# Two GATv2 blocks and a GNN layer: TensorE centres the first norm while source rows are gathered, and setup loads, a table and a set of statistics move

## The chip, the cores and the metric

The kernel runs on one NeuronCore of one Trainium2 chip. Its engines run side by side, each with its own queue of instructions: TensorE (PE, its weight loads are PEld), VectorE (DVE), ScalarE (ACT), GpSimd (POOL) and SyncE (SP). TensorE multiplies from SBUF into PSUM; the transfers between HBM and SBUF are issued by SP, ScalarE and GpSimd and carried out by 16 DMA engines. The metric is the device time of one execution in microseconds (us), the median of several.

## The reference

A table x of N = 50,000 nodes by C = 64 channels, E = 25,000 edges whose targets `dst` are sorted, edge attributes of DE = 16 and of 64 channels, and H = 4 heads.

```python
h = jnp.maximum(_layernorm(x, axis=-1), 0.0)
x = x + _L0_gnn_ref(h, edge_index, edge_attr_16, ...)   # two GATv2 blocks; returns its result + h
h = jnp.maximum(_layernorm(x, axis=-1), 0.0)
x = x + _L1_gnn_ref(h, edge_index, edge_attr_64, ...)   # edge MLP, mean by target, node MLP
...
# one GATv2 block: graph norm over all nodes and relu, then attention over edges + one self loop per node
h = relu(_graph_norm(x, batch, gn_weight[i], gn_bias[i], gn_mean_scale[i]))
f = leaky_relu(xl[src] + xr[dst] + ee, 0.2)             # xl = h @ Wl, xr = h @ Wr, ee = ea @ We
logits = einsum('ehc,hc->eh', f, att); alpha = softmax of logits over the edges of a target
out = segment_sum(xl[src] * alpha, dst).mean(over heads) + bias
# an MLP of the second layer
h = h @ W1 + b1; h = relu(batchnorm(h) * g + be); return h @ W2 + b2
```

The graph norm (`batch` is all zeros) and the batch norms need a mean and a variance over all nodes or edges before the next step can begin, so the work falls into stages.

## The kernel before

Most nodes have no edge but their self loop. For those a block's output is a fixed map of the node's own row, and it is computed densely, 30 rows to each of 128 partitions at a time (a **step**; 13 of them, and a tail of 80 rows). A step is 5 **units** of 6 rows a partition; turned upright (two rows of 64 channels to 128 partitions) a unit is a tile of 128x384. Targets of edges are corrected afterwards: edges go through in 50 **chunks** of 512, four tiles of 128, and results are scattered to the table row by row, one indirect transfer of 128 rows a tile, 200 tiles in all. Inside a chunk the edges of one target stand side by side; `last_row` marks the last edge of each target.

Order of the stages on the path (each ends in a meeting of engines or a barrier):

1. `dense_norm` (L428): relu(layernorm(x)) of all rows to `T[0]` (in the trace, table_x), with the sums for the first graph norm. A program block of its own. SP loads a step's rows from x, VectorE sums each row (L506), GpSimd centres (L547), ScalarE squares (L570), VectorE reduces the squares (L515), ScalarE takes the root (L578), VectorE inverts (L523), GpSimd scales (L556), ScalarE applies relu (L589) and stores. TensorE transposes the result (L607) and VectorE counts each unit with bn_stats (L532). Two buffers of each kind. SP's queue also carries the loads of the weights (`setup_loads`, L307), spread over the steps.
2. Next program block: ScalarE issues 24 loads into scratch (`setup_scratch`, L328, issues at L348); VectorE waits for all of them and works out the edge marks (`setup_edges`) and the attention weights (`gat_weights`), then the coefficients of the first graph norm (`norm_coefficients`, L614). That function issues its small loads and a move of half the statistics to other partitions (`moved`), in this order, on ScalarE's queue, and begins with bn_aggr (L650). Later the same function serves the second graph norm (gn1) and the two batch norms (bn1, bn2).
3. `gat_base` (L755): for every row the self-loop output of block 1: transpose (L819), norm and relu on ScalarE, the product with `wmean` in both orders (L822 by rows, and upright for the next norm's statistics), VectorE copies out (L908) and counts, ScalarE stores to table_x of block 2. Beside it SP loads x again, VectorE adds x and `T[0]` (L901) and SP stores the sum as table_xt, which the edge network reads later.
4. `gat_logits` (L964) for block 1: logits of every edge chunk. HT ("edge_channels") holds for each edge the source's x in the lower and the target's `T[0]` row in the upper 64 channels. GpSimd fills it by 400 indirect gathers (`gather_edges`, L920, one gather at L933), source rows four chunks (LEAD) ahead of target rows, from the second block's start on. The source rows get their layer norm here (centre, scale on VectorE). TensorE turns a chunk into one PSUM bank, projects the self part (L1085), adds the edge part (L1093), and the logits (L1107). `found` (L1099) multiplies the target's channels by `wrow`, and `mask` on VectorE (L1281) keeps that base output at marked edges and counts it with bn_stats, for the second norm's statistics: it is what the dense base output of such targets contributed.
5. `gat_softmax`, then `gat_values` (L1410): weighted sums over the edges of a target by a scan (L1535), new rows through `wrow`, scattered to table_x by GpSimd (`scatter_loop`, L1609). `mark` and `count` keep the new output at marked edges upright and count it, in channels 64 to 127. The first set of marked statistics (stage 4) is subtracted and the second added in gn1.
6. Logits (gathers of table_x at L960, `gather_sources`), softmax and values of block 2; the changes are scattered into table_dy.
7. `edge_network` (L1633), first half: GpSimd gathers changes (L1857), while `node_loads` (L1703), `node_turns` (L1728) and others compute, for all rows in between, the base output of block 2 (L1738), its sum with table_xt and table_dy, its layer norm and the first node product, by a slot plan (`first_slot`, `second_slot`). bn1; second half, scattering into table_mean.
8. `node_hidden`, bn2, `node_out`.

## Time and profile before

| | |
|---|---|
| device time, median of 3 runs | 2443.21 us (2443.12 to 2447.02) |
| the profiled execution's own time | 2449.43 us |
| its span, first to last instruction | 2447.6 us |
| PE busy | 1633.2 us, 67% |
| PEld busy | 842.2 us, 34% |
| DVE busy | 1622.5 us, 66% |
| ACT busy | 846.1 us, 35% |
| POOL busy | 1551.0 us, 63% |
| granted TensorE clock, mean | 0.82 |
| DMA | 377.35 MB, mean 154 GB/s |

Stages on the clock of the profile: the dense norm 0 to 128.4 us, setup and first coefficients to 203, base stage to 358, first logits to 690, softmax to 737, values 753 to 1012, second coefficients to 1041, second block to 1652, edge network 1666 to 2282 with bn1 from 1963 to 1990, node stages to 2447.

How to read the rows below. Times are in us, of one profiled execution; "x40" is a number of instructions, L908 a line of the kernel. A **windows** row cuts a stretch out of the span: its bounds and length, then the busy time and the count of instructions of PE, PEld, DVE, ACT and POOL, then the mean clock that TensorE was granted (1.00 is 2.4 GHz, 0.50 is 1.2 GHz), the busy share of the DMA engines, and GB/s. A **group** row is a line, engine and operation with its operands (out<-in, partitions x elements): busy us in all, mean ns of one, then after the bar the idle time of the engine just before them and what ended most of it. A **timeline** row is a start, a duration, an engine and its instruction; in brackets the idle time before it and what ended that. A **DMA** row gives the issuing queue, the count, KB of each and the median us from issue to landing. A **wait** row gives who waited for whom: us in all, times, longest.

### The profile page before, as it was taken

The numbers are of one execution on the slowest core, as the hardware profiler recorded it, in microseconds if no ns is written. First come the engines' busy times: TensorE is split into PE (matmuls) and PEld (weight loads), VectorE is DVE, ScalarE is ACT, GpSimd is POOL, SyncE is SP. The second block draws the span as 40 slices with busy tenths as digits, with TensorE's granted clock in tenths as the row PEclk, the third lists the DMA queues.
The fourth block names the chain that finished last, engine by engine and source line by source line (L and its number), as shares of the span: only waits on it lengthen the run. The fifth ranks groups of instructions, "written<-read, shape, count | busy, mean of one in ns | idle before, by whom it ended". The sixth has DMA issues, their size and how long they took to land. (4 is left out here: it accounts for less than half of the span.)

```text
span 2447.6 us, 25811 instructions
## 1 busy us (share of the span) xinstructions
PE 1633.2 (67%) x6675; PEld 842.2 (34%) x6675; DVE 1622.5 (66%) x2535; ACT 846.1 (35%) x1414; POOL 1551.0 (63%) x1461
## 2 busy tenths in 40 slices
PE   2415868888928999278885599863566657665346
PEld 2304652222203333122221244331333336554245
DVE  7944668999966777355664655543776766654487
ACT  3401326666610000078884000002454533432015
POOL 7757777777605777677770277775777737777201
PEclk8657988999968999689998699976788876775579
DMA  5557983333415454133331366524656533522578
GB/s 208 197 99 255 357 304 95 111 107 109 103 37 161 148 156 142 20 86 97 97 95 58 123 207 188 174 90 159 210 173 207 143 139 138 186 73 69 235 280 330
DMA packets 202659, 377.35 MB, mean 154 GB/s; under 512 B 61475, under 2 KB 117803, under 8 KB 202399
## 3 DMA queue, kind: packets, MB, share of 16 engines
q1 hardware_dynamic: 130270, 271.59, 32.3%
q0 software_dynamic: 46704, 52.62, 8.9%
q10 hardware_dynamic: 25552, 51.63, 6.3%
q8 instruction: 51, 0.84, 0.1%
q14 instruction: 82, 0.66, 0.1%
HBM read 242.86 MB, written 138.60 MB: 156 GB/s over the span
## 5 line engine op out<-in xcount | busy, mean ns | idle before, releaser
L1609 POOL DMA_INDIRECT table_dy<-gv_out,sidx x200 | 196.5, 983 | 167.5 <-DVE gv_out L1542 105.9
L1609 POOL DMA_INDIRECT table_x<-gv_out,sidx x200 | 196.5, 983 | 156.2 <-ACT gv_out L1591 100.0
L1609 POOL DMA_INDIRECT table_mean<-en_out,sidx x200 | 230.1, 1150 | 95.8 <-issue 59.1
L1857 POOL DMA_INDIRECT en_changes<-table_dy,gidx x200 | 227.1, 1136 | 76.7 <-issue 60.9
L933 POOL DMA_INDIRECT edge_channels<-in_x,gidx x200 | 200.5, 1003 | 75.8 <-issue 70.1
L960 POOL DMA_INDIRECT gs_rows<-table_x,gidx x200 | 202.3, 1011 | 71.9 <-issue 61.1
L933 POOL DMA_INDIRECT edge_channels<-table_x,gidx x200 | 199.4, 997 | 61.0 <-issue 61.0
L1477 PE MATMUL bank<-gv_weighted,wout 128*64 128x512 f32 x400 | 210.4, 652 | 27.5 <-DVE gv_weighted L1518 27.5
L1093 PE MATMUL bank<-gl_difference,wedge 80*128 80x512 f32 x400 | 202.6, 630 | 0.0
L1779 ACT ACTIVATE en_node_hidden<-bank,AB 128x384 f32<-128x384 f32 x66 | 43.9, 665 | 429.3 <-PE bank L1749 424.7
L1085 PE MATMUL bank<-gl_destination,wself 64*128 64x512 f32 x200 | 118.3, 674 | 83.3 <-DVE gl_self L1235 77.1
L1158 ACT ACTIVATE gl_self<-bank,eem 128x512 f32<-128x512 f32 x200 | 126.4, 683 | 93.2 <-PE bank L1107 89.9
L1235 DVE SCALAR_TENSOR_TENSOR gl_self<-bank,gl_self 128x512 f32<-128x512 f32 x200 | 130.1, 686 | 27.6 <-PE bank L1093 24.9
L1535 DVE TENSOR_TENSOR_SCAN edge_channels<-gv_goes_on,edge_channels,bank 64x512 f32<-64x512 bf16 x98 | 124.2, 1267 | 26.3 <-PE bank L1477 26.0
L1518 DVE TENSOR_TENSOR gv_weighted<-bank,gv_alpha 128x1024 f32<-128x1024 f32 x100 | 121.9, 1219 | 28.7 <-DMA gv_goes_on<-last_row 14.0
L1460 PE MATMUL bank<-edge_channels,wdiff 128*128 128x512 f32 x200 | 117.8, 674 | 31.4 <-ACTq L202 31.4
L1228 DVE TENSOR_TENSOR gl_difference<-edge_channels,gl_destination 64x512 f32<-64x512 f32 x100 | 68.3, 683 | 102.3 <-ACT gl_destination L1151 52.8
L1738 PE MATMUL bank<-wmean,en_node_hidden 128*128 128x128 f32 x390 | 83.5, 370 | 59.1 <-DVE en_node_sum L1820 58.3
L1085 PE MATMUL bank<-edge_channels,wself 64*128 64x512 f32 x200 | 121.1, 688 | 0.0
L1093 PEld LDWEIGHTS bank<-gl_difference,wedge 80*128 80x128 f32 x400 | 69.2, 193 | 138.4 <-issue 136.4
L1591 ACT ACTIVATE gv_out<-bank 128x256 f32<-128x256 f32 x50 | 19.2, 383 | 271.2 <-DMA table_x<-gv_out,sidx 190.9
L2065 PE MATMUL bank<-w2a,en_summed 65*128 65x65 f32 x400 | 74.6, 349 | 55.5 <-DVE en_out L2039 42.6
(285 smaller groups left out, 3948.9 us busy)
## 6 DMA issues: line engine op xcount, KB each, us to landing
gv_alpha<-alpha_row SPq DMA_DIRECT2D x400, 128.0 KB
h_sum<-in_x SPq DMA_DIRECT2D x13, 960.0 KB, 4.8
table_x<-h_out ACTq DMA_DIRECT2D x13, 960.0 KB, 3.7
gb_sums<-in_x SPq DMA_DIRECT2D x13, 960.0 KB, 7.2
gb_rows<-table_x ACTq DMA_DIRECT2D x13, 960.0 KB, 6.6
table_xt<-gb_sums SPq DMA_DIRECT2D x13, 960.0 KB, 8.2
table_x<-gb_next ACTq DMA_DIRECT2D x13, 960.0 KB, 10.9
en_node_sum<-table_xt SPq DMA_DIRECT2D x13, 960.0 KB, 5.2
```

The costliest lines, as they stand in the source:

```text
L933: pool.indirect_dma_start(m["HT"][:, at:at + C], None, table[:, :], bass.IndirectOffsetOnAxis(ap=m["gidx"][:, t, side:side + 1], axis=0)). ...
L960: pool.indirect_dma_start(m["G"][i % AHEAD][:, j, :], None, m["T"][1][:, :], bass.IndirectOffsetOnAxis(ap=m["gidx"][:, t, 0:1], axis=0)).t ...
L1085: nc.tensor.matmul(z_bank[i % 2][f][:, :], m["wself"][f * C:(f + 1) * C, f * P:(f + 1) * P], of, start=True, stop=False, skip_group_check= ...
L1093: nc.tensor.matmul(z_bank[i % 2][f][:, :], m["wedge"][:, f * P:(f + 1) * P], DA[i % RING][:, :], start=False, stop=True, skip_group_check= ...
L1158: nc.scalar.activation(RS[i % 2][:, f, :], z_bank[i % 2][f][:, :], ACT.Relu, bias=m["eem"][:, f:f + 1]).then_inc(rs, 1)
L1235: nc.vector.scalar_tensor_tensor(RS[i % 2][:, f, :], z_bank[i % 2][f][:, :], 0.0, RS[i % 2][:, f, :], ALU.max, ALU.subtract).then_inc(apar ...
L1460: nc.tensor.matmul(diff_bank[c % 2][:, :], m["wdiff"][:, :], HT[:, c * CH:(c + 1) * CH], start=True, stop=True).then_inc(apart, 1)
L1477: last = nc.tensor.matmul(unit_bank[c % 2][0:C, :], m["wout"][:, f, :], V[c % 2][:, f, :], start=f == 0, stop=f == 1)
L1518: nc.vector.tensor_tensor(V[c % 2][:, :, :], diff_bank[c % 2][:, :].unsqueeze(1).to_broadcast([P, 2, CH]), AL[c % RING][:, :, :], ALU.mult ...
L1535: nc.vector.tensor_tensor_scan(HT[0:C, first:first + CH], CB[c % RING][0:C, :], unit_bank[c % 2][0:C, :], HT[0:C, first - 1:first] if c el ...
L1609: pool.indirect_dma_start(table[:, :], bass.IndirectOffsetOnAxis(ap=m["sidx"][:, t:t + 1], axis=0), OE[k][:, j, :], None, bounds_check=N - ...
L1857: pool.indirect_dma_start(G[p % RING][:, j, :], None, m["DY"][:, :], bass.IndirectOffsetOnAxis(ap=m["gidx"][:, t, 0:1], axis=0)).then_inc( ...
```

## The change

- `dense_norm` is rewritten. The caller lays x out a second time as `xT`, with channels on partitions (two rows of 64 to 128 partitions). TensorE multiplies a step of it by `mid`, the identity less 1/64 in each 64x64 diagonal block, and so gives centred rows; ScalarE copies them out of PSUM and squares; VectorE reduces, inverts, and applies max(x, 0) and the scale in one scalar_tensor_tensor with two SBUF inputs, in place. TensorE transposes and VectorE counts, as before. SP loads, and SP stores too. GpSimd computes nothing here.
- GpSimd gathers the source rows of the first EARLY = 20 chunks in this block; `gather_edges` begins with target rows and gathers the other source rows in turn.
- The scratch loads join the setup loads in this block, on SP's queue.
- `norm_begin` issues a norm's small loads and `moved`, with `moved` first; for gn0 ahead of `gat_weights` and `setup_edges`, elsewhere right before the coefficients.
- `gat_base` no longer makes table_xt; the edge network loads x and `T[0]` instead, and TensorE adds `T[0]` into the base bank by a product with the identity.
- `found` and `mask` leave `gat_logits`, and `turn` gets the free bank as its second. In `gat_values`, `wrow` is 128 columns wide, so that `mark` has the old base output in the lower and the new one in the upper 64 partitions, and one bn_stats counts both. `mark` now overwrites all of a chunk's HT and waits for the next chunk's scan.

```diff
+EARLY = 20
...
         with gat, ExitStack() as edges:
             m["HT"] = edges.enter_context(nc.sbuf_tensor("edge_channels", [P, EP], F32))
...
+            scratch = setup_scratch(nc, a, m, parts)
             with programs(nc) as (block, held):
+                zeroed, indexed, loaded = sems(held, nc, "setup", "zeroed", "indexed", "loaded")
+                clear_setup(nc, block, m, weights, zeroed)
+                gather_early(nc, block, a, m, indexed)
+                dense_norm(nc, block, held, a, m, setup_loads(a, m, weights) + scratch, zeroed, indexed, loaded)
+            with programs(nc) as (block, held):
...
+                gn0 = norm_begin(nc, block, early, m, "gn0", a["gn_weight"][0:1, :], a["gn_bias"][0:1, :], a["gn_mean_scale"][0:1, :])
+                with parts:
+                    gat_weights(nc, block, early, m, weights, parts)
                     setup_edges(nc, block, early, m, parts)
...
+def gather_early(nc, block, a, m, indexed):
...
+        pool.wait_ge(indexed, 16)
+        for c in range(EARLY):
+            gather_chunk(nc, pool, m, c, 0, a["x"], m["rows_landed"])
...
+def dense_norm(nc, block, held, a, m, others, zeroed, indexed, other_loaded):
...
+    XRING, RING, MIDS, TURNS = 2, 3, 3, 5
...
+            sp.dma_start(m["gidx"][:, :, :], a["gidx"]).then_inc(indexed, 16)
+            for s in range(XRING):
+                load(s)
+            sp.wait_ge(zeroed, 10 + 4 * NBLOCKS)
+            few = -(-len(others) // (STEPS - 3))
+            for s in range(STEPS):
+                load(s + XRING)
+                for to, of in others[s * few:(s + 1) * few]:
+                    sp.dma_start(to, of).then_inc(other_loaded, 16)
+                p, t = shape(s)
+                sp.wait_ge(scaled, s + 1)
+                sp.dma_start(rows_of(table, s), CEN[s % RING][0:p, 0:t, :]).then_inc(stored[s % RING], 16)
...
+                        last = nc.tensor.matmul(mid_bank[u % MIDS][:, j * P:(j + 1) * P], XC[s % XRING][:, at:at + P], m["mid"][:, :],
+                                                start=True, stop=True)
...
+            for slot in range(STEPS + 2):
+                centre(slot)
+                turn(slot - 2)
...
+                    nc.scalar.activation(CEN[s % RING][0:p, q * SUB:q * SUB + t, :],
+                                         mid_bank[u % MIDS][0:p, 0:t * C].rearrange("p (t c) -> p t c", c=C), ACT.Copy).then_inc(copied, 1)
...
+            for slot in range(STEPS + 1):
+                root(slot - 1)
+                copy(slot)
+                square(slot)
...
+                    nc.vector.scalar_tensor_tensor(x, x, 0.0, r[0:p, 1, 0:t].unsqueeze(2).to_broadcast([p, t, C]),
+                                                   ALU.max, ALU.mult).then_inc(scaled, 1)
...
+            for slot in range(STEPS + 3):
+                vary(slot - 1)
+                count(slot - 3)
+                scale(slot - 1)
...
+def norm_begin(nc, block, held, m, stage, weight, bias, mean_scale, low=NSUB, rest=(NSUB, 1), shift=None):
...
+        act.dma_start(stats[0:C, groups - rest[1] - high:groups - rest[1], :], stats[C:P, 0:high, :]).then_inc(moved, 16)
+        for n, row in ((2, weight), (3, bias), (4, mean_scale), (8, shift)):
+            if row is not None:
+                act.dma_start(v[:, n:n + 1], row.rearrange("a c -> c a")).then_inc(loaded, 16)
...
-                nc.vector.tensor_tensor(XX[k][0:p, 0:t, :], XX[k][0:p, 0:t, :], X[k][0:p, 0:t, :], ALU.add).then_inc(joined, 1)
...
+        for c in range(NCH):
+            gather_chunk(nc, pool, m, c, 1, m["T"][0], m["landed"])
+            if c + EARLY < NCH:
+                gather_chunk(nc, pool, m, c + EARLY, 0, a["x"], m["rows_landed"])
...
+        turn_bank = banks[0:2]
...
-                if not back:
-                    found(i)
...
-                    if i:
-                        mask(i - 1)
...
+                    sp.dma_start(LB[k][:, :], m["last_row"][at].partition_broadcast(P)).then_inc(loaded[k], 16)
...
-                    nc.tensor.matmul(pass_bank[c % 2][C:P, :], m["wrow"][:, :], HT[:, c * CH:(c + 1) * CH],
+                    nc.tensor.matmul(pass_bank[c % 2][:, :], m["wrow"][:, :], HT[:, c * CH:(c + 1) * CH],
...
+                dve.wait_ge(summed, min(c + 2, NCH))
+                nc.vector.tensor_tensor(HT[:, c * CH:(c + 1) * CH], pass_bank[c % 2][:, :], LB[c % RING][:, :],
                                         ALU.mult).then_inc(marked, 1)
...
-                for to, table in ((XD, m["XT"]), (DY, m["DY"]), (T1, m["T"][1])):
+                for to, table in ((XD, a["x"]), (DY, m["DY"]), (T0, m["T"][0]), (T1, m["T"][1])):
...
+                    last = nc.tensor.matmul(base_bank[:, j * P:(j + 1) * P], m["ident"][:, :], two, start=False, stop=True,
+                                            skip_group_check=True)
```

## Rows read from the trace of the kernel before

**Rows 1.** Windows: stretch, length, busy PE PEld DVE ACT POOL, clock, DMA share, GB/s.
```profile
0.00:128.40 128.40, 41.66 (x196) 37.22 (x196) 112.37 (x136) 50.80 (x44) 91.00 (x47) 0.73 0.57 207
...
128.40:154.20 25.80, 0.00 (x0) 0.00 (x0) 0.00 (x0) 0.00 (x0) 11.79 (x13) 0.58 0.84 128
...
203.00:358.00 155.00, 122.97 (x720) 96.30 (x720) 96.30 (x146) 42.65 (x66) 121.54 (x110) 0.91 0.92 337
...
450.00:550.00 100.00, 89.69 (x323) 28.23 (x320) 95.20 (x208) 65.36 (x128) 75.82 (x80) 1.00 0.39 110
...
753.00:1012.00 259.00, 239.19 (x780) 93.18 (x779) 183.86 (x196) 19.16 (x50) 195.55 (x199) 0.97 0.43 135
...
1666.00:1963.00 297.00, 179.61 (x761) 99.74 (x761) 202.07 (x307) 138.26 (x253) 227.12 (x200) 0.80 0.58 187
```

**Rows 2.** Groups of instructions: busy us, mean ns of one | idle before.
```profile
L1845 DVE SCALAR_TENSOR_TENSOR en_node_centred<-en_node_centred,en_node_rows 128x1920 f32<-128x1920 f32 (+1 forms) x14 | 28.3, 2021 | 0.5
...
L515 DVE TENSOR_REDUCE h_rows<-h_squares 128x30 f32<-128x1920 f32 (+1 forms) x14 | 28.1, 2007 | 1.8 <-ACT h_squares L570 1.8
...
L532 DVE BATCH_NORM_STATS2 stats<-bank 128x384 f32 (+1 forms) x65 | 31.3, 547 | 1.1 <-PE bank L607 0.7 <-issue 0.3
...
L1792 ACT ACTIVATE en_node_normed<-bank 128x384 f32<-128x384 f32 x66 | 31.7, 481 | 1.4 <-PE bank L1766 0.5 <-PE bank L1769 0.2
...
L570 ACT ACTIVATE h_squares<-h_centred 128x1920 f32<-128x1920 f32 (+1 forms) x14 | 23.6, 1683 | 12.0 <-POOL h_centred L547 11.7
...
L523 DVE RECIPROCAL h_rows<-h_rows 128x30 f32<-128x30 f32 (+1 forms) x14 | 4.6, 328 | 4.1 <-ACT h_rows L578 4.1
```

**Rows 3.** Timeline, block 1's end to the coefficients: start, us, engine [idle before].
```profile
131.86 0.37 ACTq L348 DMA_DIRECT2D pt<-in_dst_pt  x1
...
154.23 0.37 DVE L378 CAST ptf<-pt 128x400 f32<-128x400 int32 x1 [25.84 <-DMA wl<-in_Wl]
...
195.28 3.69 DVE L650 BATCH_NORM_AGGREGATE small<-stats 64x2 f32<-64x786 f32 x1 [10.05 <-DMA stats<-stats]
```

**Rows 4.** Timeline of the base stage, then the group of its copies.
```profile
338.44 2.14 DVE L901 TENSOR_TENSOR gb_sums<-gb_sums,gb_rows 128x1920 f32<-128x1920 f32 x1
...
339.44 1.96 POOL L933 DMA_INDIRECT edge_channels<-in_x,gidx  x1 [0.30 <-issue]
...
347.31 2.14 DVE L901 TENSOR_TENSOR gb_sums<-gb_sums,gb_rows 128x1920 f32<-128x1920 f32 x1
...
L908 DVE COPY gb_next<-bank 128x384 f32<-128x384 f32 x66 | 36.1, 548 | 42.3 <-DMA table_x<-gb_next 30.5 <-PE bank L822 10.6 <-PE bank L819 0.7
```

**Rows 5.** Group and timeline of first logits stage, timeline of second coefficients.
```profile
L1281 DVE TENSOR_TENSOR gl_marked<-bank,gl_last 64x512 f32<-64x512 f32 x50 | 34.7, 694 | 2.4 <-PE bank L1099 0.9
...
674.72 1.98 PE L1093 MATMUL bank<-gl_difference,wedge 80*128 80x512 f32 x4
...
676.64 1.07 PE L1099 MATMUL bank<-edge_channels,wrow 64*64 64x512 f32 x2
...
676.82 0.69 DVE L1235 SCALAR_TENSOR_TENSOR gl_self<-bank,gl_self 128x512 f32<-128x512 f32 x1 [0.17 <-PE bank L1093]
...
677.65 0.68 PE L1085 MATMUL bank<-gl_destination,wself 64*128 64x512 f32 x1
...
679.70 1.99 PE L1093 MATMUL bank<-gl_difference,wedge 80*128 80x512 f32 x4
...
1024.33 0.62 ACTq L632 DMA_DIRECT2D stats<-stats  x1
```

**Rows 6.** DMA (KB, us to landing), a group and GpSimd's wait in the edge network.
```profile
h_sum<-in_x SPq DMA_DIRECT2D x13, 960.0 KB, 4.8
...
en_node_second<-table_x SPq DMA_DIRECT2D x13, 960.0 KB, 9.6
...
L1738 PE MATMUL bank<-wmean,en_node_hidden 128*128 128x128 f32 x390 | 83.5, 370 | 59.1 <-DVE en_node_sum L1820 58.3 <-ACT en_node_hidden L1779 0.8
...
POOL table_mean L1609 <- DVE en_out L2039: 36.7, 6, 35.2
```

More of the change, by code:

```diff
@@ L50 @@
 ZCOLS = NSUB * SUB // 2 * P + TAIL
-LEAD = 4
 NB = SUP // SUB
@@ L251, in two_by_two @@
             part(count // 2, k, **kind)
-def staggered(eng, count, *parts, peel=False):
-    least, most = min(ahead for _, ahead in parts), max(ahead for _, ahead in parts)
-    first = ((2 if peel else 0) - least + 1) // 2
-    last = (count - 3 - most) // 2 + 1
-    def slot(i, k):
-        for part, ahead in parts:
-            pairs, q = divmod(k + ahead, 2)
-            if not isinstance(i, int):
-                part(i + pairs if pairs else i, q)
-            elif 0 <= 2 * (i + pairs) + q < count - 1:
-                part(i + pairs, q)
-            elif 2 * (i + pairs) + q == count - 1:
-                part(i + pairs, q, tail=True)
-    def pair_of_slots(i):
-        for k in range(2):
-            slot(i, k)
-    for i in range(-most // 2, first):
-        pair_of_slots(i)
-    with eng.Fori(first, last) as i:
-        pair_of_slots(i)
-    for i in range(last, (count - least + 1) // 2):
-        pair_of_slots(i)
 def clear_setup(nc, block, m, weights, zeroed):
@@ L325, in setup_loads, with setup_scratch @@
     return loads
-def setup_scratch(nc, block, held, a, m, ctx):
+def setup_scratch(nc, a, m, ctx):
     for name, shape, dt in (
@@ L342, in setup_scratch @@
         loads += [(m["wl2"][r * C:(r + 1) * C, b, :], a["Wl"][b]) for r in range(2)]
[L343 to L348 removed]
+    return loads
 def setup_edges(nc, block, held, m, ctx):
@@ L487, in _, with load @@
-            load(sp, NSUP // 2, 1, tail=True)
-            for k in range(2):
-                sp.wait_ge(stored[k], 16 * (NSUP // 2 + 1))
-                if sum_table is not None:
-                    sp.wait_ge(sum_stored[k], 16 * (NSUP // 2 + 1))
+            def load(s):
+                if s < STEPS:
+                    if s >= XRING:
+                        sp.wait_ge(apart, units(s - XRING)[-1] + 1)
+                    p, w = (C, TAIL) if s == NSUP else (P, SUP // 2 * P)
+                    at = s * (SUP // 2 * P)
+                    sp.dma_start(XC[s % XRING][0:p, 0:w], a["xT"][0:p, at:at + w]).then_inc(loaded[s % XRING], 16)
@@ new lines, in count @@
+            def count(s):
+                for u in units(s):
+                    p, w = flat(u)
+                    dve.wait_ge(turned, u + 1)
+                    nc.vector.bn_stats(m["stats"][0:p, 2 * NSUB if u == UNITS - 1 else u, :],
+                                       turn_bank[u % TURNS][0:p, 0:w]).then_inc(counted, 1)
+            dve.wait_ge(zeroed, 10 + 4 * NBLOCKS)
+            nc.vector.tensor_tensor(m["mid"][:, :], m["mid"][:, :], m["ident"][:, :], ALU.add).then_inc(made, 1)
@@ new lines, in _ @@
+            for slot in range(STEPS + 3):
[3 more added lines that the diff above has]
+def norm_begin(nc, block, held, m, stage, weight, bias, mean_scale, low=NSUB, rest=(NSUB, 1), shift=None):
+    moved, loaded = sems(held, nc, stage, "moved", "loaded")
+    v, stats, groups, high = m["small"], m["stats"], low + sum(rest), rest[0]
+    @block.scalar
+    def _(act):
+        act.dma_start(stats[0:C, groups - rest[1] - high:groups - rest[1], :], stats[C:P, 0:high, :]).then_inc(moved, 16)
+        for n, row in ((2, weight), (3, bias), (4, mean_scale), (8, shift)):
+            if row is not None:
+                act.dma_start(v[:, n:n + 1], row.rearrange("a c -> c a")).then_inc(loaded, 16)
+    return moved, loaded
@@ L561, in _, with norm_coefficients @@
+def norm_coefficients(nc, block, held, m, stage, AB, mean_scale, begun, low=NSUB, rest=(NSUB, 1), shift=None, marked=False):
+    with ExitStack() as ctx:
+        varied, rooted, made, spread, dv, gone_over, brought = sems(
+            held, nc, stage, "varied", "rooted", "made", "spread", "dve_chain", "gone_over", "brought")
+        moved, loaded = begun
+        v = m["small"]
+        stats, groups = m["stats"], low + sum(rest)
         @block.scalar
         def _(act):
-            act.sem_inc(normed, 2)
@@ L1120, in _ @@
                 project_edge(i)
-                if not back:
-                    found(i)
             logits(NCH - 1)
@@ L1308, in _ @@
                 set_apart(i)
-            if not back:
-                mask(NCH - 1)
 def gat_softmax(nc, block, held, m, b):
```

442 lines of the change are left out of this document (164 added, 278 removed).

## The prediction, before the result was known

> **What bounds the kernel now.** I read the share of each engine first: TensorE and VectorE are at two thirds, no engine is full, so the answer differs by stage and I cut the span into windows [rows 1]. The reader is to see three things there. While the first norm runs (0 to 128.4), VectorE is busy 112 of 128 us. From 128.4 to 154.2 no engine but GpSimd works: 25.8 us of waiting for setup loads. In the base stage (203 to 358) the DMA moves 337 GB/s at a share of 0.92, the highest of these windows. In the first logits stage (450 to 550 stands for it) VectorE is busy 95 of 100 us. In the values stage (753 to 1012) and in the edge network's first half GpSimd sets the pace: 199 scatters in 259 us are 1.30 each, which is the 0.98 us of one and the 0.30 us issue gap seen in [rows 4]; 200 gathers take all of 297 us. So the edits in the first 690 us can shorten the path, and those in the two GpSimd-bound stages can hardly but lengthen it. After that I read the groups of instructions [rows 2, 6], then the timeline where stages meet [rows 3 to 5], then the DMA landings and GpSimd's waits [rows 6].
>
> **Block 1, the dense norm.** GpSimd's centring and scaling, the row-sum reduce, the relu and 14 loads of x leave. TensorE centres instead (3 matmuls a unit, 15 a step), ScalarE copies 5 units out of PSUM and squares, VectorE reduces, inverts, scales with max folded in, and counts. VectorE per step, from [rows 2]: reduce 2.15, a tensor_scalar (taken as the reciprocal's row) 0.33, five counts 31.3/65 x 5 = 2.41, reciprocal 0.33, scale 2.16 (28.3 us over 13 full steps and a small one): 7.38 us. ScalarE needs 5 x 0.48 (31.7/66) + 1.8 = 4.2 and a root, so it hides. The transposes were there before and as many matmuls join them; TensorE was busy 42 of 128 us and has room. Store and load of a step now share SP's queue: a 960 KB load landed in 4.8 us, and one behind two others in 9.6 [rows 6], so about 2.4 us per transfer ahead, 7.2 us here; the load is issued more than a step before ScalarE needs its product, so it hides, by estimate up to 9 us; each us beyond is 1/3 us a step, as three steps share the loop. First scale finished at 17 to 20 us (load 4.8, copies 2.4, square 1.8, reduce, root, scale, and the start), then 12 x 7.4 and a tail of 6: VectorE ends near 114.
> GpSimd meanwhile gathers 80 of the 200 row tiles. Undisturbed, one costs 0.94 + 0.30 = 1.25 us [rows 4], so 100 us from about 4.5. But [rows 4] show a gather that began inside a VectorE op with two SBUF inputs: the op ended at 340.58, the gather at 341.40, 1.02 us late. Over the base stage a gather cost 155/110 = 1.41 [rows 1]; 110 x 0.16 over 13 such ops is 1.3 us each. The new scale is as long and runs 13 times: +17 us. GpSimd ends at 122 and sets the end of the block, 6 us earlier than before. Bounds: 114 if the scale disturbs nothing, 145 if setup loads also delay the landings (rivals).
> The Trainium skill (SBUF — State Buffer, "Who interferes with whom") says that a VectorE op with two SBUF inputs contends only with GpSimd ops that read SBUF, and infers that a tensor_tensor leaves descriptor generation alone. By that rule the block would end near 114; the row shows a tensor_tensor delaying a gather, so the sum goes by the row.
>
> **Setup and first coefficients.** The 24 scratch loads move into block 1 with the others, six a step on SP (about 3 us of issue in a 7.4 us step, behind the step's load, ahead of its store, which waits for the scale anyway). VectorE starts 3.5 us after the block instead of 25.8 (131.86 against 154.23 [rows 3]): at 125.5. Its chain was 31.0 us (to 185.2, as 195.28 less the 10.05 idle); four extra ops for the wider weight add 0.8. The 10.05 us wait for the moved statistics goes, as norm_begin issues that DMA before the chain; its four issues stand on ScalarE's queue ahead of the stores of the mark rows, which nobody needs before the values stage, and the 31 us chain covers their landing; without that cover 10 us come back. So bn_aggr starts at 157.4 instead of 195.28: -38 us, of which 6 are block 1.
>
> **Base stage.** Table_xt goes: 13 full loads of x, 13 stores, 13 adds of 2.14 us, half the traffic. What remains is TensorE's chain: two steps without a stall started 8.87 us apart [rows 4], 13 x 8.9 = 116, tail and fill at the lower clock 6. VectorE now waits 30.5 us for its own stores [rows 4]. These shrink but may not vanish: a pair's load and two stores sit on one queue, so the first store lands 7.2 us after that load's issue, by estimate 1 to 1.5 us late in each of 6 pairs; I take 8. Stage: 130 + 5 of fetching against 155, -20. Bounds: -33 (no wait at all, first step at full clock) and 0 (stores set it still).
>
> **First logits stage.** 13 VectorE instructions a chunk, 208 in 100 us: 16 chunks, 6.25 us each [rows 1]. Removed per chunk are the mask, 0.69 [rows 5], its count (0.547 for 384 columns [rows 2], so 0.7 for 512) and a matmul of 1.07 [rows 5]. VectorE would need 4.8. TensorE then is a loop: edge product ends (674.72 + 1.98 = 676.70), VectorE sets apart to 677.51, the next self product starts at 677.65, the next edge product at 679.70: 4.98 us [rows 5]. The removed matmul filled the 0.95 us gap (676.64), and the transposes of the chunk two ahead, 89.7/16 - 4.03 - 1.07 = 0.5 us, fit there instead, so the loop stays. VectorE's other 3.5 us end after the first edge product and the second set-apart still waits for the second product: about 5.06; I take 5.1. The last chunks, which have no norm left, already run at 4.98: 46 chunks x 1.15 = -53. Bounds: -58 (5.0) and -35 (5.5, the transposes in series).
> Gathers must keep up: block 2 issues destination and row chunks in turn up to chunk 29, then destinations alone; 320 x 1.26 from 127 end at 530, while the stage opens at 300 (358 - 38 - 20), the first chunk some 10 later and the last near 560. The cover is 30 us; at 1.35 us a gather it is gone.
>
> **Later stages.** Values: the marking product gets 128 output rows, marking and counting 128 partitions instead of 64; partitions are no term of such rows (0.694 for 64 of them in L1281, 0.69 for 128 in L1235, both of 512 columns [rows 5]). Mark now waits for the scan issued just before it: a drain of 0.1 us on VectorE, which is busy 184 of 259 us there. Behind it queue the counts and the next weigh; GpSimd's scatters cover it: 0, and 5 us (50 x 0.1) without that cover. Second coefficients: moved statistics issued first instead of after four 0.62 us issues [rows 5], one bn_aggr fewer: -3. The two batch norms: two issues each, -2. Edge network: 14 more loads, 65 x 3 more matmuls; the existing three of a unit take 83.5/65 = 1.28 us [rows 6]. Each is due a slot before VectorE needs it; GpSimd waited for VectorE's output 36.7 us, of which 35.2 in one piece at the start [rows 6], so it is the pace there too. I take +1; bounds 0 and +83.
>
> **Sum.** -38 - 20 - 53 - 5 + 1 = -115 us. The profiled execution took 2449.4 us (span 2447.6), 6.2 above the median of the runs, 2443.2. The sum gives 2334 for such an execution and 2328 for the median.
>
> **Rivals.**
> (a) The gathers are not held up by the scale: GpSimd is done at 105, VectorE ends block 1 at 114. 2320. For it: other rows have short two-input ops beside gathers with no delay; against: the 1.41 us of the base stage. 0.12. The rule of the Trainium skill's page named above would bring this case.
> (b) The logits loop keeps 5.5 us or more, because ScalarE (65.4/16 = 4.1 us a chunk, with waits between) or TensorE's order sets it: +20, 2348. 0.13.
> (c) Block 1 is held by DMA: the scratch loads alone took 25.8 us at a share of 0.84 [rows 1], now beside loads, stores and gathers whose landings GpSimd waits for two chunks back: +10 to +25, 2346. 0.12.
> (d) The base stage's stores still set it, and the halved traffic, which is what this edit is for, buys nothing: +20, 2348. 0.06.
> (e) The edge network becomes TensorE's: half the 83 us on the path, 2370; all, 2411. 0.04.
> (f) On the other side: the clock. Logits0 was granted 1.00, 2.4 GHz, with TensorE busy 90 of 100 us. If the thinner chain were granted 1.2 GHz, the 4.03 us of products in a 4.98 us loop double: 9 us a chunk, 50 x 3.9 = +195, 2523. It decides from 7.4 us a chunk (115/50 = 2.3 more). Against: 5.6 less the 1.07 is 4.5 of 5.1, as dense as 90 of 100. 0.02.
>
> **How the numbers follow.** Forecast 0.51 (2310 to 2342). 2328 is the sum of the likeliest terms. To hold 8 in 10 the range takes in (a), (b), (c) and (d) with their spread: 2302 to 2364; left out are (e), (f) and the far ends. 0.2% (5 us) is about what a measurement of this kernel can tell from no change. All cases but (f) are faster by more: faster 0.97, same 0.01, slower 0.02.
>
> **What would show it.** Block 1 should end near 122 with GpSimd last and gathers of about 2.2 us beside each scale; VectorE's setup begins within 4 us of it and runs into bn_aggr with no wait; base stage at 8.9 us a step, DMA near 220 GB/s; logits0 at 5.1 us a chunk, TensorE at 1.00, last gather before the last chunk; values and edge stages as long as now. I am wrong if a gather waits for landings in block 1, if chunks of logits0 wait for gathers, or if GpSimd idles in the edge network.

## The result and the profile after

The changed kernel takes 2321.76 us (median of 4 runs, 2319.01 to 2329.21) against 2443.44 us before (2443.12 to 2447.02): a ratio of 0.9501, 95% interval 0.9482 to 0.9520. The forecast was 2328, within 2302 to 2364. The profiled execution took 2320.97 us, its span is 2318.9.

To see where the time came from, I noted when the same events happen in both timelines; between two events lies a stage. The spans differ by 128.7 us, the medians by 121.7, as the profiled execution of before was 6.0 us above its median and that of after 0.8 below.

| from | to | before, us | after, us | difference | predicted |
|---|---|---|---|---|---|
| start | bn_aggr of the first coefficients | 195.28 | 163.95 | -31.3 | -38 |
| that | first copy of the base stage | 16.53 | 16.50 | 0 | 0 |
| that | first VectorE copy of the first logits stage | 150.10 | 127.43 | -22.7 | -20 |
| that | its last set-apart | 323.79 | 261.76 | -62.0 | -53 |
| that | first bn_aggr of the second coefficients | 336.18 | 335.01 | -1.2 | 0 |
| that | first set-apart of block 2 | 32.51 | 28.75 | -3.8 | -3 |
| that | last scatter of block 2 | 596.88 | 592.24 | -4.6 | 0 |
| that | first to last gather of the edge network, its barrier ahead | 303.82 | 302.70 | -1.1 | +1 |
| that | first scatter of its second half (bn1) | 35.19 | 33.91 | -1.3 | -1 |
| that | end (second half, node stages, bn2) | 457.32 | 456.65 | -0.7 | -1 |

No edit touches the stage from the first set-apart of block 2 to its last scatter; its -4.6 shows how far two executions differ. The experiments below show the same: with block 1 unchanged in five of them, the second block began between 129.0 and 132.9 us; the base stage, first copy to last count, took 122.8 to 126.3 us wherever it was unchanged, where the changed kernel itself took 123.4. Differences of up to 4 us between two single traces are read with that in mind.

The windows of after (stretch, length, busy time of PE, PEld, DVE, ACT, POOL, clock, DMA share, GB/s), to be set beside [rows 1]:

```profile
0.00:125.00 125.00, 80.63 (x588) 75.42 (x588) 92.63 (x123) 58.49 (x96) 92.32 (x102) 0.90 0.79 258
125.00:132.00 7.00, 0.00 (x0) 0.00 (x0) 0.00 (x1) 0.00 (x0) 0.00 (x0) 0.56 0.01 1
178.00:304.00 126.00, 111.88 (x715) 88.63 (x714) 70.36 (x132) 42.21 (x66) 95.20 (x102) 0.99 0.63 211
450.00:550.00 100.00, 89.88 (x362) 33.39 (x361) 85.94 (x218) 80.05 (x162) 66.22 (x69) 1.00 0.41 115
638.00:896.00 258.00, 230.86 (x777) 100.84 (x775) 178.61 (x195) 18.82 (x49) 194.82 (x200) 0.95 0.47 146
1541.00:1829.00 288.00, 194.22 (x971) 120.99 (x971) 199.72 (x302) 136.14 (x250) 226.30 (x200) 0.84 0.63 217
```

The wait of 25.8 us for setup loads is gone, but 7 us in which no engine is counted busy stand in its place. The base stage moves 211 GB/s at a share of 0.63, where it was 337 at 0.92, and TensorE is now busy 112 of 126 us. In the logits stage VectorE falls from 95 to 86 us in 100. The values stage and the edge network's first half are as long as before, GpSimd with its 200 transfers in both.

The timeline of after, in block 1, at its end, at the coefficients and in the base stage (start, us, engine, in brackets the idle time before it and what ended that), then GpSimd's drain instructions at the ends of program blocks (least, median and longest ns, first and last start):

```profile
16.90 2.16 DVE L561 SCALAR_TENSOR_TENSOR h_centred<-h_centred,h_rows 128x1920 f32<-128x1920 f32 x1
17.15 2.72 POOL L412 DMA_INDIRECT edge_channels<-in_x,gidx  x1 [0.30 <-issue]
...
65.49 2.15 DVE L550 TENSOR_REDUCE h_rows<-h_squares 128x30 f32<-128x1920 f32 x1
...
66.67 0.94 POOL L412 DMA_INDIRECT edge_channels<-in_x,gidx  x1 [0.30 <-issue]
...
81.23 5.34 PE L487 MATMUL bank<-mid,h_channels 128*128 128x128 f32 x30 [9.44 <-DMA h_channels<-in_xT]
...
88.97 2.15 DVE L550 TENSOR_REDUCE h_rows<-h_squares 128x30 f32<-128x1920 f32 x1 [9.29 <-ACT h_squares L530]
...
123.20 0.95 POOL L412 DMA_INDIRECT edge_channels<-in_x,gidx  x1 [0.31 <-issue]
...
132.01 3.41 DVE L672 TENSOR_REDUCE attributes_mean<-attributes 128x1 f32<-128x3125 f32 x1 [7.00 <-PEq L198]
...
163.95 3.69 DVE L622 BATCH_NORM_AGGREGATE small<-stats 64x2 f32<-64x786 f32 x1 [0.23 <-DVE nWB L384]
...
221.69 0.56 DVE L853 COPY gb_next<-bank 128x384 f32<-128x384 f32 x1 [5.44 <-DMA table_x<-gb_next]
...
L196 POOLq DRAIN  x3: 1186/7239/14190, 116.6 to 2312.0; - x3
```

A gather that began 0.25 us into the new scale ended 0.81 us after the scale, as in [rows 4]. All 13 gathers that began under a scale ended 0.81 or 0.82 us after it, and 12 of them took over 1.2 us; the 17 that began under the reduce (L550), as long but with one SBUF input, took 0.94 or 0.95 us, as the one at 66.67 did. At 79.7 to 89 VectorE waited 9.3 us behind a late load of xT, for which TensorE waited to 81.23.

The last early gather ends at 124.15, VectorE's last count at 125.01, and the next block begins at 132.01. What fills the time between is GpSimd's drain at the block's end (L196): it began at 116.57 and took 14.19 us, to 130.76, which is 6.61 us after the last gather; the meeting of the engines takes the rest. The next block's first instruction came at 131.86 before [rows 3], so block 1 itself became no shorter. It takes in the early gathers and the scratch loads in the same time, and the 31.3 us of the table's first line come from behind it: 22.2 of the setup wait and 9.8 of the wait ahead of bn_aggr (10.05 us in [rows 3], now 0.23), less 0.7 of a longer chain. VectorE still waits for its own store in the base stage.

One turn of the first logits stage, from one edge product to the next, beside [rows 5]:

```profile
503.90 1.98 PE L1022 MATMUL bank<-gl_difference,wedge 80*128 80x512 f32 x4
...
505.72 0.60 PE L1006 MATMUL bank<-ident,edge_channels 128*128 128x128 f32 x4
...
505.99 0.69 DVE L1157 SCALAR_TENSOR_TENSOR gl_self<-bank,gl_self 128x512 f32<-128x512 f32 x1 [0.17 <-PE bank L1022]
...
506.83 0.66 PE L1014 MATMUL bank<-gl_destination,wself 64*128 64x512 f32 x1 [0.51 <-DVE gl_self L1157]
...
508.87 1.98 PE L1022 MATMUL bank<-gl_difference,wedge 80*128 80x512 f32 x4
```

4.97 us a turn: products, set-apart, products, with the transposes (L1006) in the gap that the mask's product filled. The mean over the stage is 4.95 (326.21 to 569.64, less 0.86 from one half to the other, over 49 turns); before it was 6.19.

The edge network's added products, and GpSimd's waits in its first half (us, times, longest), beside [rows 6]:

```profile
L1653 PE MATMUL bank<-wmean,en_node_hidden 128*128 128x128 f32 x390 | 97.0, 337 | 46.6 <-DVE en_node_sum L1737 45.8 <-ACT en_node_hidden L1696 0.8
L1655 PE MATMUL bank<-en_node_first,ident 128*128 128x128 f32 x390 | 90.0, 319 | 0.0
```

```profile
POOL en_changes L1774 <- issue: 60.2, 197, 0.4
...
POOL en_changes L1774 <- DVE en_sums L1825: 0.6, 2, 0.3
```

The 390 products with the identity take 90 us of TensorE, and GpSimd's gathers waited 0.6 us for VectorE: the products are hidden.

### The profile page after: what moved, and what is told of

Same layout as the page of the kernel before. It is cut to its first block and busy times, and to the rows that moved or that the text cites. A ratio compares the mean times of both kernels' runs of the same rounds, so it can differ in the third digit from the quotient of the medians.

```text
span 2318.9 us, 26632 instructions
## 1 busy us (share of the span) xinstructions
PE 1613.7 (70%) x7359; PEld 908.0 (39%) x7359; DVE 1491.4 (64%) x2412; ACT 848.4 (37%) x1466; POOL 1457.1 (63%) x1436
## 5 line engine op out<-in xcount | busy, mean ns | idle before, releaser
L412 POOL DMA_INDIRECT edge_channels<-table_x,gidx x200 | 192.1, 960 | 69.2 <-issue 60.7
L1387 PE MATMUL bank<-gv_weighted,wout 128*64 128x512 f32 x400 | 205.7, 639 | 25.8 <-DVE gv_weighted L1428 25.7
L1428 DVE TENSOR_TENSOR gv_weighted<-bank,gv_alpha 128x1024 f32<-128x1024 f32 x100 | 121.2, 1212 | 30.6 <-DMA gv_last<-last_row 13.9
L1653 PE MATMUL bank<-wmean,en_node_hidden 128*128 128x128 f32 x390 | 97.0, 337 | 46.6 <-DVE en_node_sum L1737 45.8
L1031 PE MATMUL bank<-gl_self,att 128*32 128x512 f32 x400 | 109.3, 626 | 3.4 <-DVE gl_self L1157 3.4
```

Of the source, the lines that this page charges most:

```text
L412: pool.indirect_dma_start(m["HT"][:, at:at + C], None, table[:, :], bass.IndirectOffsetOnAxis(ap=m["gidx"][:, t, side:side + 1], axis=0)). ...
L1387: last = nc.tensor.matmul(unit_bank[c % 2][0:C, :], m["wout"][:, f, :], V[c % 2][:, f, :], start=f == 0, stop=f == 1)
L1428: nc.vector.tensor_tensor(V[c % 2][:, :, :], diff_bank[c % 2][:, :].unsqueeze(1).to_broadcast([P, 2, CH]), AL[c % RING][:, :, :], ALU.mult ...
```

## The experiments

Each is the changed kernel with one part put back or one thing different; the last two combine two and three. Besides the medians I give the place in the profile, as the kernel of before itself lay between 2442.63 and 2449.03 in the four sets of comparisons; ratios are against before in the same set (the changed kernel: 0.9501).

**mask_back.** The first logits stage, the values stage and the marked statistics as they were.

```diff
+                if not back:
+                    found(i)
...
+                    if i:
+                        mask(i - 1)
...
+        turn_bank, base_bank = (banks[0:2], None) if back else ((banks[0], banks[0]), banks[1])
```

> The changed kernel, with the masked base statistics back in the first logits stage (its product, mask and count a chunk, one turn bank) and the values stage as before. Theory (the thinner chunk is worth what the trace shows, 4.95 against 6.19 us a set-apart, times 49): the stage is 60 us longer again, values unchanged, second coefficients +1: 2382, between 2374 and 2388. Rival (the stage was waiting for gathers before and gained from the 80 early ones): 2322 to 2335, with chunks of about 5.2 us.

Measured: 2375.05 us, ratio 0.9705 (0.9687 to 0.9724). The stage's window is the one of before again:

```profile
450.00:550.00 100.00, 90.02 (x322) 28.24 (x320) 95.19 (x210) 65.44 (x128) 61.63 (x65) 1.00 0.43 105
```

6.08 us a chunk; first to last set-apart 298.99 us instead of 243.43, the values stage as long. The time is at the lower end of the theory's range (2374 to 2388). So the edit is worth 55.6 us in its stage and 53 at the end, and the early gathers, which this kernel has too, do not alone make the chunk much shorter (6.08 us, 6.19 before).

**vector_load and tensor_load.** What in the mask was it, VectorE's two operations or TensorE's product? Each kernel adds one of them and nothing else.

```diff
+                    for n in range(2):
+                        nc.vector.bn_stats(m["marked_stats"][:, (i + 25 * n) % NCH, :], FILL[:, :, :].rearrange("p t c -> p (t c)"))
```

> The changed kernel with two more bn_stats of a constant 128x512 tile a chunk on VectorE in the first logits stage, 1.4 us a chunk by the 0.69 us of a row of 512 columns, where mask and count stood; no product, no load, two turn banks still. Theory (VectorE was the pace of the stage before, 95 of 100 us): 4.34 us of VectorE a chunk now, 5.75 with these and some waits, so 5.8 to 6.1 us a chunk instead of 4.95: 2364 to 2379. Rival (the removed product or the single turn bank set the pace): 5.1 us or less, 2320 to 2329.

```diff
                 project_edge(i)
+                if not back:
+                    nc.tensor.matmul(logit_bank[i % 2][PARTS * LANE:P, :], m["linear"][:, :], DA[i % RING][:, :], start=True, stop=True)
```

> The changed kernel with one more product of 80x32 by 80x512 a chunk on TensorE in the first logits stage, where the mask's product stood, into partitions of the logits bank that nobody reads. Theory (VectorE was the pace before; TensorE's loop has a gap of 0.8 us less the transposes in it): 0.1 to 0.6 us more a chunk, 2327 to 2350. Rival (the removed product set the pace): 1.1 us or more a chunk, 2375.

Measured: 2346.30 us (ratio 0.9575, 0.9548 to 0.9603) and 2348.85 us (0.9593, 0.9563 to 0.9623). The windows, VectorE's load first:

```profile
450.00:550.00 100.00, 81.31 (x328) 30.20 (x327) 96.68 (x236) 72.40 (x148) 77.75 (x74) 1.00 0.37 109
```

```profile
450.00:550.00 100.00, 100.00 (x363) 30.42 (x361) 78.19 (x199) 74.15 (x147) 77.75 (x74) 1.00 0.36 106
```

5.42 and 5.55 us a chunk: +0.47 and +0.60, and 1.13 with both in mask_back. My theory had VectorE as the pace and gave the product little. vector_load missed it, between theory and rival; tensor_load lies at the upper edge of its range. So the product is worth about as much as VectorE's two operations. Each load fills its own engine (96.7 and 100.0 of 100 us), and the two sum to 1.07 of the 1.13. A turn that runs through both engines in series (products, set-apart, products) would do that, but this reason is argued from the timeline. The single turn bank, which mask_back has as well, was not tried alone; if the two loads simply add, 0.06 us a chunk is left for it. Had only one of the two left the stage, about half of the gain would have come.

**early_0.** `EARLY = 0`: every gather in the second block.

> The changed kernel with EARLY = 0: all 400 gathers in the second block. Theory (the thinner logits stage needs the early gathers): 400 gathers of 1.26 us from 132 end at 637 at the earliest, the last set-apart some 25 us after, at 660 instead of 570; the first block may end up to 9 us earlier with no gathers in it: 2402, between 2395 and 2415. Rival (the gathers were never a bound, as before they had been done 25 us ahead of the stage's end): 2313 to 2325.

Measured: 2418.06 us, ratio 0.9881 (0.9865 to 0.9898), slower than the theory's upper bound by 3. The last target gather ends at 629.10, the last gather of source rows at 634.09, and the last set-apart begins at 668.74. VectorE's sums of the source rows wait for gathers, and TensorE, busy 77 of 100 us, is granted 0.61:

```profile
DVE gl_rows L1164 <- DMA edge_channels<-in_x,gidx: 110.4, 19, 9.1
```

```profile
450.00:550.00 100.00, 76.95 (x180) 23.28 (x180) 42.55 (x110) 43.02 (x80) 76.13 (x79) 0.61 0.28 75
```

So the thinner logits stage needs the 80 early gathers. `EARLY = 0` also puts a chunk's source rows behind its target rows, where the kernel before had them four chunks ahead, and the lower clock stretches the stage; what each of these adds is not shown. VectorE's end in block 1 stayed (125.50), so the gathers do not slow the norm visibly; and the second block began at 126.77, 1.27 us after it and not 7.

**xt_back.** The base stage and the node part of the edge network as they were, with table_xt.

```diff
-                for to, table in ((XD, a["x"]), (DY, m["DY"]), (T0, m["T"][0]), (T1, m["T"][1])):
+                for to, table in ((XD, m["XT"]), (DY, m["DY"]), (T1, m["T"][1])):
...
+                nc.vector.tensor_tensor(XX[k][0:p, 0:t, :], XX[k][0:p, 0:t, :], X[k][0:p, 0:t, :], ALU.add).then_inc(joined, 1)
```

> The changed kernel, with the table of x plus normed x made in the base stage and read by the edge network as before. Theory (the base stage was held by its stores and by DMA): base stage 20 to 24 us longer, edge network 1 to 3 us shorter, 2342. Rival (the halved traffic buys nothing, TensorE's chain sets the stage either way): 2320 to 2326. Second rival (the additional loads and products of the edge network take back a good part): edge network 8 us or more shorter, 2332.

Measured: 2341.00 us, ratio 0.9558 (0.9539 to 0.9577). The base stage, first copy to last count, is 143.1 us instead of 123.4, at before's rate:

```profile
178.00:323.00 145.00, 119.56 (x714) 93.62 (x712) 94.37 (x145) 41.62 (x65) 114.21 (x102) 0.94 0.92 344
```

First to last gather of the edge network is 290.4 us instead of 287.1: not shorter without the added loads and products. The theory's 2342 came, its shorter edge network did not. What they cost is less than executions differ: with the same edge network the other traces have 284.7 to 290.5 us. The edit brings back the loads and stores and VectorE's 14 adds (28.1 us) together; which of them makes the base stage longer was not tried apart.

**store_by_step.** What of the remaining waits for stores in the base stage can be had:

```diff
+                step(i, 0)
+                load(i + 1, 0)
+                step(i, 1, between=lambda: store(i, 0))
+                load(i + 1, 1, tail=last)
+                store(i, 1)
```

> The changed kernel with the base stage's first store of a pair issued in the middle of the next step instead of behind that step's load. Theory (VectorE waits 5.4 us a pair for that store, 3.7 of it on the path; TensorE, busy 112 of 126 us, is the next bound): the stage is 8 to 12 us shorter, 2312. Rival (DMA throughput sets the stage, the wait goes to the loads or to the second store): 0 to 3 us, 2320.

Measured: 2315.85 us, ratio 0.9471 (0.9436 to 0.9507). The groups of copies, after first and then this kernel:

```profile
L853 DVE COPY gb_next<-bank 128x384 f32<-128x384 f32 x66 | 36.2, 548 | 55.5 <-PE bank L773 32.6 <-DMA table_x<-gb_next 21.5 <-PE bank L770 0.8
```

```profile
L855 DVE COPY gb_next<-bank 128x384 f32<-128x384 f32 x66 | 36.5, 552 | 44.9 <-PE bank L773 43.5 <-PE bank L770 0.8
```

The wait for stores, 21.5 us, is gone, yet the stage is only 4.3 us shorter (119.03 us): a pair of steps takes 18.54 (235.54 to 254.08) instead of 18.3 to 20.0 in the middle of the stage. That lies between theory (8 to 12) and rival (0 to 3): half of the wait for stores came back as waiting for TensorE (L770 and L773, 33.4 us to 44.3), whose chain takes 9.27 us a step here.

**scratch_back.** The scratch loads again on ScalarE's queue in the second block.

```diff
-                dense_norm(nc, block, held, a, m, setup_loads(a, m, weights) + scratch, zeroed, indexed, loaded)
+                dense_norm(nc, block, held, a, m, setup_loads(a, m, weights), zeroed, indexed, loaded)
...
+                    for to, of in scratch:
+                        act.dma_start(to, of).then_inc(m["fetched"], 16)
```

> The changed kernel, with the 24 scratch loads back on ScalarE's queue in the second block. Theory (GpSimd, done at 124, sets the end of the first block; the 9.3 us for which VectorE waited there were beside it): the first block ends where it does now, VectorE's setup starts 20 to 24 us later, 2343. Rival (the scratch loads cost the first block their 9 us): its end comes 8 to 10 us earlier, 2333.

Measured: 2341.70 us, ratio 0.9559 (0.9537 to 0.9580). VectorE's setup starts 20.4 us later:

```profile
119.75 0.94 POOL L420 DMA_INDIRECT edge_channels<-in_x,gidx  x1 [0.30 <-issue]
...
152.41 3.41 DVE L681 TENSOR_REDUCE attributes_mean<-attributes 128x1 f32<-128x3125 f32 x1 [33.35 <-DMA wl<-in_Wl]
```

Block 1 ends 5.9 us earlier by VectorE (119.06, where six kernels with these loads in the same block had 123.7 to 127.8), so the loads in it do cost VectorE time. By GpSimd, which sets the end, it is 3.5 us (120.69), hardly outside the 121.1 to 125.1 of those six; the net is what the theory gave.

**inverse_in_psum.** The scale reads one operand from SBUF and one from PSUM.

```diff
+                    inverse = m["bank"][2][0:p, 32 * (s % 2):32 * (s % 2) + t]
+                    nc.vector.reciprocal(inverse, r[0:p, 1, 0:t]).then_inc(inverted, 1)
...
+                    nc.vector.scalar_tensor_tensor(x, x, 0.0, inverse.unsqueeze(2).to_broadcast([p, t, C]),
```

> The changed kernel with the reciprocal of the dense norm written into a PSUM bank, so that the scale reads one operand from SBUF and one from PSUM (two centring banks instead of three make room). Theory (a VectorE operation with two SBUF inputs holds up gathers that begin under it: 12 gathers lost 13.9 us): every gather takes 0.95 us, the early gathers end near 110, the second block starts 1.3 us after VectorE's end at 125 instead of 7.9 us after the last gather: 126.5 instead of 132, 2316. Rival (any VectorE operation of 2 us holds them up): no change, 2320 to 2324.

Measured: 2329.99 us, ratio 0.9518 (0.9492 to 0.9544), not faster. The timeline:

```profile
71.67 2.15 DVE L562 SCALAR_TENSOR_TENSOR h_centred<-h_centred,bank 128x1920 f32<-128x1920 f32 x1
...
72.71 0.94 POOL L412 DMA_INDIRECT edge_channels<-in_x,gidx  x1 [0.30 <-issue]
...
138.01 3.41 DVE L673 TENSOR_REDUCE attributes_mean<-attributes 128x1 f32<-128x3125 f32 x1 [1.29 <-PEq L198]
```

The scale is as long, and a gather that begins under it takes 0.94 us. Thirteen began under a scale here too, and of the 80 early gathers none took over 1.2 us, where 12 had lost 13.9 us in all; they ended at 113.10. With the reduce in the trace of after, it is the second SBUF input that holds them, and not the length of the operation. The time did not follow: a step takes 7.9 us instead of 7.1, VectorE ends at 136.72, and the second block starts 1.29 us after that. I put this down to the two centring banks instead of three, which no run tried alone.

**ring_3, early_17 and both.** `XRING` 3 instead of 2 for the loads of xT, `EARLY = 17`, and the two together.

> The changed kernel with three buffers instead of two for the loads of the dense norm. Theory (VectorE's 9.3 us wait there is a load that comes late; the block's end is set by GpSimd's last gather plus 7.9 us): VectorE is done at 113 to 117 instead of 125, the second block starts at 127 to 132 instead of 132, 2319. Rival (VectorE's end sets the block): second block 9 us earlier, 2312. Second rival (DMA throughput, not the number of buffers, holds VectorE): VectorE done at 122 or later, 2322.

> The changed kernel with EARLY = 17, 12 early gathers fewer. Theory (the second block starts the later of 7.9 us after the last early gather and 1.3 us after VectorE's end): early gathers end near 106, VectorE at 125 as now, second block at 126.5 instead of 132; the last target gather stays near 537 and the last set-apart comes at 564, 27 us behind: 2316. Rival (the 7 us gap at the block's end has nothing to do with gathers): second block still at 132, 2322.

> The changed kernel with three load buffers in the dense norm and EARLY = 17. Theory (both ends of the first block move, as each alone can't): VectorE done at 113 to 117, early gathers at 103 to 107, second block at 114 to 119, 13 to 17 us earlier; last target gather near 533, last set-apart near 555: 2307. Rival (DMA holds VectorE): second block at 124 to 126, 2316.

Measured: 2320.46 (ratio 0.9512, 0.9488 to 0.9535), 2315.88 (0.9494, 0.9471 to 0.9516) and 2312.06 us (0.9468, 0.9448 to 0.9488). The start of the second block, in this order:

```profile
129.66 3.41 DVE L672 TENSOR_REDUCE attributes_mean<-attributes 128x1 f32<-128x3125 f32 x1 [7.00 <-PEq L198]
```

```profile
128.33 3.41 DVE L672 TENSOR_REDUCE attributes_mean<-attributes 128x1 f32<-128x3125 f32 x1 [1.29 <-PEq L198]
```

```profile
120.38 3.41 DVE L672 TENSOR_REDUCE attributes_mean<-attributes 128x1 f32<-128x3125 f32 x1 [1.30 <-PEq L198]
```

| kernel | VectorE's last count | last early gather | second block starts |
|---|---|---|---|
| after | 125.01 | 124.15 | 132.01 |
| early_0 | 125.50 | none | 126.77 |
| inverse_in_psum | 136.72 | 113.10 | 138.01 |
| ring_3 | 122.67 | 121.79 | 129.66 |
| early_17 | 127.04 | 108.14 | 128.33 |
| both | 119.08 | 107.41 | 120.38 |

Six kernels, one rule: the block starts 7.9 us after the last early gather or 1.3 us after VectorE's last count, whichever is later. ring_3 missed on VectorE, which ended at 122.67 and not at 113 to 117: its second rival came true, both in VectorE's end (122 or later) and in the time (2322). The loads came in time, but ScalarE then waited 4.3 us for the store of three steps before, so a third buffer moved the wait from a load to a store; that DMA throughput sets it, as the rival has it, was not tested further. early_17 gained 3.7 us here, and the base stage took 2.9 longer in that execution, which the runs don't explain. Both together start the block 11.6 us earlier, where the theory had 13 to 17 and 2307 us; 9.8 are left at the last set-apart and 7.4 at the end. The 11.6 are of one execution: all_three has the same block 1 and starts the second block at 124.83, 7.2 us earlier.

**all_three.** The two and store_by_step.

> The kernel with three load buffers, EARLY = 17 and the base stage's first store of a pair issued in the middle of the next step. Theory (the gains add, 15 us in the first block and 5 in the base stage, and the logits stage still finds its gathers done, with 16 us to spare): 2301. Rival (the gathers become the bound: the last target gather stays at 533 and the stage can't end less than 20 us after it): 2305 to 2310, with waits for gathers in the last chunks.

Measured: 2313.21 us (ratio 0.9474, 0.9456 to 0.9491), the same as without the third; the theory missed by 12. Block 1's VectorE ended at 123.54 in this execution. The base stage took 119.9 us, but now TensorE waits for a gather near the end of the logits stage:

```profile
PE bank L1008 <- DMA edge_channels<-table_x,gidx: 1.2, 1, 1.2
```

The last target gather comes at 544.87 and the last set-apart 18.3 us later; in the changed kernel it was 32.5. So the rival's wait is there, and little cover is left, but it cost little: that turn took 5.80 us instead of 4.98. At the last set-apart this kernel is 3.3 us behind the one with two edits. Its second block began 4.45 us later by block 1, and its first turn of the stage took 7.36 us instead of 6.31. The rival's time, 2305 to 2310, missed too. The best versions are the last two; the one with three load buffers and 17 early chunks takes 2312.06 us against 2321.76. The runs of the two kernels do not overlap (2310.74 to 2313.55 and 2319.01 to 2329.21), but they are of different sets, and the intervals of the ratios touch at their ends; the profile, one execution of each, shows 7.4 us.

## Why the prediction was right, and where its steps missed

The forecast was 6 us too long for the median and 13 for the profiled execution (2334 against 2320.97). That it came so close is in part luck: the stages missed by +7 (first coefficients), -3 (base stage), -9 (first logits stage) and, in one that no edit touches, -5 us.

**Setup and first coefficients**: right in kind (the 25.8 us and the 10.05 us waits went), 7 us short in size. The failed term is "VectorE starts 3.5 us after the block". I took it from [rows 3], where the block ended with ScalarE's store. A block that ends with gathers on GpSimd is followed by 7.9 us, as the table of six shows, of which GpSimd's drain takes 6.6. The chain itself was 31.7 us, where 31.8 was said.

**Block 1**: GpSimd was done at 124, where 122 was said, but by luck, as a sum of two misses. The hold by the scale was 13.9 us instead of 17; five waits for landings, 5.7 us above the issue gap, were not in the sum, and stood among the signs of being wrong. VectorE was not done at 114 but at 125: rival (c), late loads, was there, 9.3 us in one piece. It cost little, because GpSimd's gathers and its drain ended later still; scratch_back and ring_3, where the gathers ended 3.5 and 2.4 us earlier, do not show it clear of what executions differ.

**What holds a gather up.** The gather at 17.15 agrees with [rows 4] and not with the inference of the Trainium skill (SBUF — State Buffer, "Who interferes with whom") that an operation of the tensor_tensor kind leaves descriptor generation alone. The same section of the Trainium skill says that a VectorE operation with at most one SBUF input, outside the 2-port modes, does not contend with GpSimd; inverse_in_psum agrees, 0 of 80 held, and so do the 17 gathers under the reduce. Rival (a) fell with the first. Why the second input matters to a gather, no run shows.

**Base stage**: -22.7 against -20. TensorE's chain is 9.27 us a step and not 8.9, and the stores take 4 us of the path and not 8 (store_by_step). Rival (d) fell by xt_back: the edit buys 19.7 us, though not shown by its traffic alone.

**First logits stage**: -62 against -53, the largest miss in us. The turn is the one worked out in the prediction, 4.97 against 4.98; the terms that were off are the 0.12 I then added for the second set-apart, which the trace does not show, and the count of 46 chunks, where 49 turns ran at 4.95. Rival (b) fell. The cover by gathers was 32.5 us where 30 was said, and early_0 shows the price of having none: 96 us.

**Later stages**: values, edge network and norms each came within about 2 us; the added products stayed hidden, so rival (e) fell.

**The clock**, rival (f): the logits stage kept 1.00, 2.4 GHz. early_0 shows the lower clock in another way: with TensorE waiting for gathers it was granted 0.61 on average there, in stretches at 1.2 and at 2.4 GHz.

Not tried alone: the new dense norm without early gathers against the old one (early_0, which has it with the rest of the change, starts the second block at 126.77, against 131.86 before), and the order of `norm_begin`; for the latter the 0.23 us ahead of bn_aggr stands, from the trace of after.

## What to carry to other kernels

Here a loop passed through two engines in turn, and work put on either lengthened it, though VectorE looked the fuller before (95 of 100 us, TensorE 90); read the turn from one product to the same product of the next round, not the busy share alone. Before thinning a stage, look up when the transfers that feed it will be done: here the change with `EARLY = 0` kept 30 of 122 us (early_0). A wait seen in a profile is worth what the next bound leaves of it: 21.5 us of waiting for stores were 4 us of time.

## What the runs showed of the hardware

- A block that ends with indirect gathers is followed by 7.9 us from the end of the last one to the next block's first instruction, 6.6 of them to the end of GpSimd's drain (124.15 to 130.76 in after); one that ends with VectorE work by 1.3 us (six kernels).
- An indirect gather that begins under a VectorE operation with two SBUF inputs ends 0.8 us after it (13 of 13 in after, up to 2.74 us instead of 0.95); under a reduce of 2.15 us with one SBUF input it takes 0.94 or 0.95 us (17 of 17). With the second input in PSUM it takes 0.94 or 0.95 us (13 of 13 in inverse_in_psum), and the operation itself 2.15 us instead of 2.16.
- 390 products of 128x128 more in the edge network, 90 us of TensorE, changed the stage (302.7 us, 303.8 before) by less than two executions differ.
